# Gates of the later experts as f32 rows, repeated over the partitions by transfers

## The diff under test

The first experts of each layer (5 in layers 0 and 1, 3 in layer 2, 4 in layer 3) keep their spread matmuls. For the others, 23 in the four layers, TensorE turns the f32 gates with four more transposes per layer into rows, one expert per partition. VectorE copies the rows to SBUF, and SyncE issues one transfer per expert that reads its row (374 values, 1,496 bytes) 128 times, once for each partition of a tile in SBUF. VectorE then takes the gate from that tile.

```diff
+        self.rows_copied = signal("gate_rows_copied", 1)
+        self.sent = range({"L0": 5, "L1": 5, "L2": 3, "L3": 4}[L], self.E)
+        self.row_in = {e: signal(f"gate_row{e}_in", 16) for e in self.sent}
+        self.spread_by_pe = [e for e in range(self.E) if e not in self.sent]
...
+        self.rows_bank = banks[0:self.E, 6, 128:128 + 2 * TOK + 1]
...
         for t in range(2):
-            mm = pe.transpose(self.turn_bank[0:96, GATE_AT[t]:GATE_AT[t] + GATED], post.parts[:, t, :, :].rearrange("p s r -> p (s r)"), post.ident_b[0:GATED, 0:GATED])
+            pe.transpose(self.turn_bank[0:96, GATE_AT[t]:GATE_AT[t] + GATED], post.parts[:, t, :, :].rearrange("p s r -> p (s r)"), post.ident_b[0:GATED, 0:GATED])
+        for h in range(2):
+            for t in range(2):
+                at = h * TOK + GATE_AT[t]
+                mm = pe.transpose(self.rows_bank[:, at:at + GATED], post.wts[:, 2 * t + h, 0:E], w("ident", 0, GATED)[0:GATED])
         mm.then_inc(self.turned.sem, 1)
...
         for e in range(3):
+            if e == 2:
+                pe.wait_ge(*self.rows_copied(1))
             spread(e)
...
-            if 3 <= e + 2 < E:
+            if e + 2 >= 3 and e + 2 in self.spread_by_pe:
                 spread(e + 2)
...
         dve.tensor_copy(post.parts_turned[:, :], self.turn_bank[0:96, 0:GATE_AT[1] + GATED]).then_inc(self.copied.sem, 1)
+        dve.tensor_copy(post.gate_rows[0:E, :], self.rows_bank[:, 0:2 * TOK]).then_inc(self.rows_copied.sem, 1)
...
-            if b % self.per == 0:
-                dve.wait_ge(*self.spread_ready(b // self.per + 1))
+            e = b // self.per
+            if b % self.per == 0 and e in self.sent:
+                dve.wait_ge(*self.row_in[e](16))
+            elif b % self.per == 0:
+                dve.wait_ge(*self.spread_ready(e + 1))
...
-            dve.tensor_tensor(post.weighed[b % 4][:, :], post.g[self.shared + b][:, :], self.weight[(b // self.per) % 3], ALU.mult).then_inc(self.weighed.sem, 1)
+            by = post.gate_in[e - self.sent.start][:, :] if e in self.sent else self.weight[e % 3]
+            dve.tensor_tensor(post.weighed[b % 4][:, :], post.g[self.shared + b][:, :], by, ALU.mult).then_inc(self.weighed.sem, 1)
...
+    def on_sync(self, sp):
+        for e in self.sent:
+            if e == self.sent.start:
+                sp.wait_ge(*self.rows_copied(1))
+            sp.dma_start(self.post.gate_in[e - self.sent.start][:, :],
+                         self.post.gate_rows[e:e + 1, :].unsqueeze(1).to_broadcast([1, 128, 2 * TOK])).then_inc(self.row_in[e].sem, 16)
```

More of the change, by code:

```diff
@@ L1212, in __init__ @@
         self.set_apart = signal("expert_set_apart", 1)
+        self.rows_copied = signal("gate_rows_copied", 1)
+        self.sent = range({"L0": 5, "L1": 5, "L2": 3, "L3": 4}[L], self.E)
+        self.row_in = {e: signal(f"gate_row{e}_in", 16) for e in self.sent}
+        self.spread_by_pe = [e for e in range(self.E) if e not in self.sent]
         self.hidden_ready, self.activated = (signal(f"expert_{n}", NB) for n in ("hidden_ready", "activated"))
         self.spread_ready, self.weighed, self.multiplied = (
-            signal(f"expert_{n}", c) for n, c in (("spread_ready", self.E), ("weighed", routed), ("multiplied", routed)))
+            signal(f"expert_{n}", c) for n, c in (("spread_ready", len(self.spread_by_pe)), ("weighed", routed), ("multiplied", routed)))
         banks = post.banks
@@ L1454, in __init__ @@
         self.parts_turned = sb("parts_turned", [96, GATE_AT[1] + GATED], BF16)
+        self.gate_rows, self.gate_in = sb("gate_rows", [16, 2 * TOK]), [sb(f"gate_in{n}", [128, 2 * TOK]) for n in range(12)]
         self.ident_b = self.w("ident_b").bitcast(BF16)
@@ L1488, in _ @@
                     attention[L].on_sync(sp)
+                    experts[L].on_sync(sp)
                 sp.wait_ge(*closing.written(1))
```

## The program it belongs to

```python
logits = jnp.einsum('bsd,de->bse', xn, Wr) + br
top_vals, top_idx = jax.lax.top_k(logits, 2)
w = jax.nn.softmax(top_vals, axis=-1)
w_full = jnp.einsum('bsk,bske->bse', w, jax.nn.one_hot(top_idx, E, dtype=w.dtype))
for e in range(E):
    h = jax.nn.gelu(jnp.einsum('bsd,dh->bsh', xn, W1[e]) + b1[e], approximate=False)
    y_e = jnp.einsum('bsh,hd->bsd', h, W2[e]) + b2[e]
    y = y + y_e * w_full[..., e, None]
```

## Where the time went without the edit

| | before |
|---|---|
| time, median of 3 | 463.63 us (463.46 to 464.28) |
| profiled execution, its own time | 462.74 us |
| its span, slowest core | 460.7 us |
| TensorE busy | 386.8 us (84%) |
| VectorE busy | 363.3 us (79%) |
| ScalarE busy | 208.1 us (45%) |
| `spread` matmuls (L1264) | 80, 244 ns each |
| gate multiplications (L1416) | 48, 542 ns each |
| layers' mixture stages, from the gates' copy (L1408) on | from 325.9 us (layer 0) and 436.9 us (layer 3) |

### Its profile

How to read it: one execution, slowest core, us unless ns; L and a number is a source line. 1 busy time by engine, 2 the same in 40 slices (tenths; PEclk the granted TensorE clock), 3 DMA queues, 4 the chain that set the end, 5 groups by cost and what they waited for, 6 DMA issues and landing times. The chain is left out here.

```text
span 460.7 us, 6650 instructions; the slowest of 8 cores (457.4 to 460.7 us)
## 1 busy us (share of the span) xinstructions
PE 386.8 (84%) x2467; PEld 196.4 (43%) x2467; DVE 363.3 (79%) x487; ACT 208.1 (45%) x442; POOL 247.5 (54%) x177
## 2 busy tenths in 40 slices
PE   8978867787888789799969977988979849997896
PEld 4612211333333344444535654446545526554542
DVE  6899999998999999989999999865637407444543
ACT  6534433345433344734534645364544406644541
POOL 4778999996899999778746556520000102001000
PEclk9989999999899999869999989999999988999999
DMA  6588942100412110120000000000000280000000
GB/s 180 143 271 234 276 128 47 53 1 28 92 49 52 50 35 1 46 55 1 1 13 6 2 17 1 0 2 1 1 1 0 48 130 21 2 1 1 0 1 8
DMA packets 12333, 23.09 MB, mean 50 GB/s; under 512 B 2598, under 2 KB 8462, under 8 KB 12302
## 3 DMA queue, kind: packets, MB, share of 16 engines
q1 hardware_dynamic: 12302, 22.68, 18.9%
HBM read 18.73 MB, written 1.92 MB: 45 GB/s over the span
## 5 line engine op out<-in xcount | busy, mean ns | idle before, releaser
L252 POOL TENSOR_TENSOR ssm_weighed<-ssm_state,ssm_c_rep 128x750 f32<-128x750 f32 (+1 forms) x111 | 193.5, 1758 | 54.3 <-DVE ssm_state L633 53.7
L575 ACT ACTIVATE work<-work,a_neg 128x750 f32<-128x750 f32 (+2 forms) x192 | 108.1, 598 | 142.2 <-PE work L340 138.3
L633 DVE TENSOR_TENSOR_SCAN ssm_state<-work,ssm_dbx 128x750 f32<-128x750 f32 (+1 forms) x92 | 155.3, 1702 | 1.1 <-ACT work L575 0.8
L340 PE MATMUL work<-ssm_stack,ssm_weights 128*128 128x512 bf16 (+7 forms) x546 | 97.3, 285 | 17.8 <-DVE ssm_state L633 9.6
L414 PE MATMUL ysum<-ssm_weighed,ssm_weights 128*32 128x187 f32 (+1 forms) x640 | 95.5, 412 | 0.4 <-POOL ssm_weighed L252 0.3
L616 DVE TENSOR_TENSOR ssm_dbx<-work,ssm_b_rep 128x750 f32<-128x750 f32 (+1 forms) x92 | 83.8, 911 | 7.2 <-PE work L340 5.2
L336 PE MATMUL work<-ssm_idle 128*128 128x256 bf16 x266 | 53.3, 283 | 29.9 <-DVE ssm_state L633 24.7
L340 PEld LDWEIGHTS work<-ssm_stack,ssm_weights 128*128 128x128 bf16 x546 | 47.2, 100 | 51.3 <-DVE ssm_state L633 26.4
L414 PEld LDWEIGHTS ysum<-ssm_weighed,ssm_weights 128*32 128x32 f32 x640 | 33.2, 111 | 40.7 <-issue 29.0
L336 PEld LDWEIGHTS work<-ssm_idle 128*128 128x128 bf16 x266 | 17.7, 98 | 73.7 <-DVE ssm_state L633 53.7
L1416 DVE TENSOR_TENSOR post_weighed<-post_g,banks 128x374 f32<-128x374 f32 x48 | 24.8, 542 | 18.3 <-PE banks L1264 11.4
(11 more groups left out here) (173 smaller groups left out, 360.2 us busy)
## 6 DMA issues: line engine op xcount, KB each, us to landing
post_weights<-post_w SPq DMA_DIRECT2D x7, 957.5 KB, 8.2
ssm_rows_in<-dx_rows SPq DMA_DIRECT2D x28, 187.5 KB, 4.0
ssm_rows_in<-dx_rows SPq DMA_DIRECT2D x24, 93.8 KB, 2.7
skew<-padded SPq DMA_DIRECT2D x3, 376.0 KB, 8.6
ssm_stack<-ssm_part SPq DMA_DIRECT2D x12, 93.8 KB, 2.6
shifted<-skew SPq DMA_DIRECT2D x6, 184.1 KB
ssm_weights<-ssm_w SPq DMA_DIRECT2D x1, 995.0 KB, 9.4
post_weights<-post_w SPq DMA_DIRECT2D x1, 958.0 KB, 10.3
```

The lines of the kernel that those rows point to most:

```text
L252: return eng.tensor_tensor(segments(weighed[u % PAST][:, 0:gr.width], gr), segments(state[u % RING][:, 0:gr.width], gr), repeated(c_rep, g ...
L340: mm = pe.matmul(work[:, at + s * gr.L + a + first:at + s * gr.L + b], selector[:, 128 * (k % 16):128 * (k % 16) + 128], stack[gr.i % 2][k ...
L575: op = act.activation(later, later, ACT.Exp, scale=a_neg[:, PAIRS * gr.layer + k:PAIRS * gr.layer + k + 1])
L633: dve.tensor_tensor_scan(state[u % RING][:, 0:gr.width], work[:, at:at + gr.width], source[:, 0:gr.width], 0.0, ALU.mult, ALU.add).then_in ...
```

## A guess before measuring

Late rows were to bound the mixtures: 3.3 us latency plus 6.5 us per transfer, one after another, made layers 19.1, 19.1, 22.9 and 66.7 us late, together 128 us, giving 592 us, range 490 to 625.

## On the chip

The kernel now needs 27.7% more time.

| | before | after |
|---|---|---|
| time, median of 4 | 463.95 us (463.46 to 464.98) | 592.2 us (591.81 to 593.55) |
| ratio to before, 95% interval | | 1.2767 (1.2741 to 1.2793) |
| span of the slowest core | 460.7 us | 589.9 us |
| TensorE clock of that core, share of full speed | 0.970 | 0.846 |

What follows compares the result with a forecast made beforehand.

Steps and rivals of the forecast that it cites:

- the rows would come too late: Mixture stages: gate rows land after TensorE needs them, 19.1 us late in layers 0 and 1, 22.9 in 2, 66.7 in 3.
- The price of a transfer: Each later expert's repeated row, 191 KB read from one partition: taken as 6.5 us.
- the middle: Transfer time between full rate, 0.7 us, and one engine's sixteenth, 11.1 us: 5.9 us, raised to 6.5.
- The slow bound: Row transfers: one partition feeds no more than one engine's sixteenth of the rate, 17 GB/s, so 11.1 us each.
- The fixed latency: Added once per layer to the row transfers: 3.3 us, from a 4.0 us DRAM transfer less 0.7 us.
- One after another: Each layer's row transfers run without overlap at 6.5 us each: 3 in layers 0 and 1, 5 in 2, 12 in 3.
- The gain on TensorE: Mixture stages: 23 spread pairs removed, 6.2 us, against 16 added f32 transposes, 3.2 us; some 3 us won if rows are on time.
- 461.8 us if rows were on time: Rival: repeats stream at 0.7 us, first landing under 3 us; layers 2 and 3 save 2 us; faster given 0.16.

## Afterwards

### Why the prediction of 592 us was right, and which of its steps were not

**The main cause.** The 23 transfers arrive late because each takes all its 128 reads from one SBUF partition, at 27.2 GB/s: 7.04 us per expert, where TensorE's spread had cost 0.27 us. With the reads spread over 128 partitions, and packets, bytes and destinations as they were, the kernel took 459.5 us instead of 592.2, against 464.5 before the change. Repeating is not the cause by itself: a row repeated 128 times from DRAM came at 300 GB/s and more, and sixteen partitions read eight times each gave 92 GB/s as neighbours and about 190 eight apart. With half a row per transfer, and as many packets, the step between gates fell from 7.07 to 3.75 us. Whether 128 different stretches of one partition would be as slow, no run shows.

**That the rows would come too late: right.** VectorE waited 133.9 us for them. From the first `up` to the residual, the four mixture stages take (from the chains) 30.20, 30.13, 42.53 and 86.34 us, against 11.23, 11.23, 21.10 and 22.35 before: 123.3 us more. The prediction had 19.1, 19.1, 22.9 and 66.7 us, 127.8; measured 19.0, 18.9, 21.4 and 64.0. Three first `up` (L1250) of the chain before:

```profile
321.13 4.67 PE banks L1250 x14
...
346.33 4.67 PE banks L1250 x14
...
431.97 4.67 PE banks L1250 x14
```

**The price of a transfer: near, but not for the reason given.** The prediction took 6.5 us, a little beyond the middle between 0.7 us (full rate) and 11.1 us (one sixteenth of it, 17 GB/s). Measured were 7.04 us. The slow bound does not hold: one partition gives 27 GB/s, not 17, and sixteen neighbours give 92, not sixteen times as much. That the middle lay so near is luck. The Trainium skill ("SBUF — State Buffer", Door 1) has four neighbouring partitions on one port and gives 27.6 GB/s for partitions 0 to 3, 104 GB/s for 0 to 15. This case bears that out, with 27.2 GB/s for one partition and, a little lower, 92 for 0 to 15; every eighth partition gave about 190. By that page those last sixteen reach eight ports.

**The fixed latency: too long.** The prediction took 3.3 us, from a transfer out of DRAM. Layer 2's first row, on partition 3, landed 8.6 us after its issue, 1.6 more than the 7.04 of the transfer; the first rows of the other layers, each with the next row on a neighbouring partition, landed after 9.2 to 9.4 us. Over all three rows of layer 0, 1.6 us fits: 22.7 us from the first issue to the last gate, and 3 x 7.04 + 1.6 is 22.7. The rows also left earlier than was put, 0.7 to 0.8 us after the gates' copy began instead of 1.6. In layer 0 the prediction's 3.3 + 3 x 6.5 is 22.8: a latency too long stood in for transfers too short.

**One after another: right in layer 0, not in layer 3.** There twelve rows came in 78.9 us from the first issue to the last gate (502.48 to 581.33), not 12 x 7.04 + 1.6 = 86.1. Expert e's row lies on partition e, and the short steps between gates, 6.4, 4.6 and 2.0 us, are those of the rows on partitions 7, 11 and 15, the last of each four. The rate in 40 slices of 507 to 581 us, where rows are all that moves:

```profile
GB/s 27 28 28 27 28 27 26 27 26 27 28 27 31 66 27 26 26 30 27 28 28 27 28 32 27 38 65 42 27 28 27 26 29 27 26 28 27 27 23 24
```

It rises to 66 and 65 GB/s at about 532 and 556 us, near the gates of partitions 7 and 11 (532.29 and 557.82). That is over twice the 27 of one partition, so two rows were moving at once there. That engines done with one four start on the next explains it, but no run showed it by itself. The overlap brought a row down to 6.4 us in the mean, (78.9 - 1.6) / 12, close to the 6.5 of a sum that had none.

**The clock was left out of the sum**, with no word why. After such a wait the next stage starts with TensorE at a lower clock: from layer 0's residual to layer 1's first `up` takes 16.21 us instead of 13.97, at a mean of 0.72 where 1.00 was granted. Over the four stretches between and behind the mixtures (2.24, 0.98, 2.24 and 0.65 us longer) that is up to 6.1 us; the second holds transfers of its own. With 123.3 it makes the 129.2 us by which the span grew, less a start 0.2 us earlier. So that the forecast fits to 0.2 us is luck: a sum 4.5 us too large stood in for 6.1 us that it did not have.

**The gain on TensorE: near in size, its terms were not.** The prediction set 6.2 us of spreads against 3.2 us of transposes, some 3 us, and 461.8 us if rows were on time. With the reads spread over 128 partitions, and the rows nearly always on time, it took 459.5 us, 4.9 us less than before (2.8 to 5.9 by the interval). Four transposes cost 0.33 us of the chain per layer, not 0.8. But a removed spread is worth less than its 0.27 us inside the loop. The chain in layer 3, first of the kernel before (L1264 is `spread`, L1250 `up`, L1255 `down`), then with the reads spread over 128 partitions (L1256 `up`, L1261 `down`):

```profile
439.38 0.27 PE banks L1264 x2
439.65 0.66 PE banks L1250 x2
440.31 0.47 PE banks L1255 x4
...
441.04 0.66 PE banks L1250 x2
```
```profile
443.02 0.82 PE banks L1256 x2
443.84 0.47 PE banks L1261 x4
444.31 0.83 PE banks L1256 x2
445.14 0.47 PE banks L1261 x4
```

A turn takes 1.30 us against 1.40 before, since `up` (L1256) stands with 0.82 us where it had 0.66 behind a spread. Only in the turns without `up` does a removed spread count in full: 0.46 us an expert instead of 0.74. In all the four stages got 2.8 us shorter; the rest of the 4.9 us lies outside them.

### What to carry to other kernels

Price a transfer within SBUF by the partitions that it reads, not by its bytes alone: a row repeated out of one partition ran at 27 GB/s here, as many bytes out of 128 partitions at 300. The DMA engines counted as 81% busy at 30 GB/s, so look at the rate too; the queue's issue instructions, most of them stretched to some 7 us in layer 3, showed it as well. If a value must stand on all partitions, 0.27 us of an engine that is already at work can be far cheaper than a transfer.

### What was not expected of the hardware

Sixteen partitions each read eight times gave 93 GB/s as neighbours and 190 GB/s eight apart. A row of 1,496 bytes repeated from DRAM reached 300 GB/s and more in the best slices, where a row repeated from SBUF gave 27; but it landed 6.2 us after its issue in the median and 4.6 at the least, where 128 SBUF partitions landed in 2.3 us. Four f32 transposes of 96 columns cost 0.33 us of the chain, less than half of the 0.8 us that the attention's transposes had suggested.
